# The per-sequence turns of a two-layer decoder written out instead of looped, with new orders of their stages

## What was changed

The loop in `all_turns` becomes a Python loop, so that all turns stand in the program one behind the other, with constants in their waits and no branch. The four strings are replaced. `Own.enter` and `Own.leave` are no longer called. Lines from 141 on are two lower in the changed file.

```diff
@@ all_turns
-    with eng.Fori(0, TURNS - 1) as it:
-        own.enter(it)
+    for it in range(TURNS - 1):
         for u, ahead, name in order:
             turn[u] = it + 1 if ahead else it
             stages[name](u)
-        own.leave(TURNS - 1)
@@ VECTOR_TURN, the last line of each
-1+a0v 0:s3b0 0:s3b1 1+k0 0:l3b0 0:l3b1 0:a22b 1+v0 0:n4 0:xT4 1+k0l 0:a32v 0+l0 0+n0
+1:s3b1 0+k0 1:l3b0 1:l3b1 1:a22b 0+v0 1:n4 0+k0l 1:xT4 0+q1 1:a32v 1+l0 1+n0 0+q2 1+a0v 0+q3
@@ TENSOR_TURN, POOL_TURN, SCALAR_TURN: replaced in the same way
...
```

More of the change, by code:

```diff
@@ L90 @@
 TENSOR_TURN = """
[L91 to L95, removed]
@@ L96 @@
-0:mx1 0:mx2 1+a22 0+a0 1+a23 0+a1a 0+a1b 0+a1c 0+a20 0+a21 1+a3m 1+a30 1+a31 0+a22 0+a23 1+a32 1+a33 0+a3m
-0+a30 0+a31 0+a32 0+a33 1+T00 1+T01 1+a50 1+a51 1+a52 1+a53 1+a60
+1:T01 1:a50 0:tr1 1:a51 0:a7 1:a52 1:a53 0:pkk 1:a60 0:pk1 0:c10 0:c11 1:a61 0:T10 0:T11 1:kv1 0:pv1 0:pv1z
+1:tr1 1:a7 0:atr 1:pkk 0:prj 1:pk1 1:c10 1:c11 0:tr2 0:a15 1:T10 0:a16 1:T11 0:a17 1:pv1 1:pv1z 0:tr3 1:atr
+0:a19 1:prj 1:tr2 1:a15 0:pk3 1:a16 1:a17 0:memp 0:c3a0 1:tr3 0:c3a1 1:a19 0:T3a0 0:T3a1 1:pk3 0:pv3a 0:pv3az
@@ L98 @@
+0:c3b0 1:memp 0:c3b1 1:c3a0 1:c3a1 0:T3b0 0:T3b1 0:pv3b 0:pv3bz 1:T3a0 1:T3a1 0:tr4 0:mx1 0:mx2 1:pv3a 1:pv3az
+1:c3b0 1:c3b1 0+a0 0+a1a 1:T3b0 0+a1b 1:T3b1 0+a1c 1:pv3b 1:pv3bz 0+a20 0+a21 1:tr4 1:mx1 1:mx2 0+a22 0+a23
+1+a0 1+a1a 1+a1b 1+a1c 0+a3m 0+a30 0+a31 0+a32 0+a33 1+a20 1+a21 1+a22 1+a23 0+T00 0+T01 1+a3m 1+a30 1+a31
+1+a32 1+a33 0+a50 0+a51 0+a52 0+a53 0+a60 0+a61 1+T00 0+kv1
 """
 SCALAR_TURN = """
-1:e3a1 0:a15s 1:h3a0 1:h3a1 1:e3b0 1:e3b1 1:h3b0 1:h3b1 0:a19s 0:qT3 1:a31s 0:e3a0 0:e3a1 0:h3a0 0:h3a1 1+a0s
@@ L101 @@
-0:e3b0 0:e3b1 0:h3b0 0:h3b1 1+v0h 1+k0h 0:a31s 0+a0s 1+qh0 1+qh1 0+v0h 0+k0h 0+qh0 0+qh1 1+e00 1+e01 1+h00
-1+h01 1+o0a 1+o0c 0+e00 0+e01 1+kvm 1+rk 0+h00 0+h01 0+o0a 1+rq 1+qT1 0+o0c 1+e10 1+e11 1+h10 1+h11 0+kvm 0+rk
-0+rq 1+a15s 0+qT1 0+e10 0+e11 0+h10 1+a19s 0+h11 1+qT3 1+e3a0
+1:h3a0 1:h3a1 0:a31s 0+a0s 1:e3b0 1:e3b1 1:h3b0 1:h3b1 0+v0h 0+k0h 1:a31s 1+a0s 0+qh0 0+qh1 1+v0h 1+k0h 0+e00
+0+e01 0+h00 1+qh0 1+qh1 0+h01 0+o0a 1+e00 0+o0c 1+e01 1+h00 0+kvm 0+rk 1+h01 1+o0a 0+rq 1+o0c 0+qT1 0+e10
@@ L104 @@
+0+e11 0+h10 0+h11 1+kvm 1+rk 1+rq 1+qT1 1+e10 0+a15s 1+e11 1+h10 1+h11 0+a19s 1+a15s 0+qT3 0+e3a0 0+e3a1
+1+a19s 0+h3a0 0+h3a1 1+qT3 0+e3b0 0+e3b1 0+h3b0 0+h3b1 1+e3a0 1+e3a1
 """
 POOL_TURN = """
-1:pq 0:rs1 0:pk 1:rs2 0:pq 1:rs3 0:rs2 0:rs3 1:rs4 1+rs0 0:rs4 0+rs0 1+rs1 1+pk
+1:rs1 1:pk 1:pq 0:rs2 0:rs3 1:rs2 1:rs3 0:rs4 0+rs0 1:rs4 1+rs0 0+rs1 0+pk 0+pq
 """
 VECTOR_TURN = """
-0:a0v 1:q1 0:k0 1:q2 1:q3 1:q4 1:ql0 1:ql1 0:v0 0:k0l 0:q1 1:s00 0:q2 0:q3 0:q4 0:ql0 0:ql1 1:s01 1:n00 1:n01
-1:l00 1:l01 0:s00 1:o0b 1:o0d 0:s01 0:n00 0:n01 1:a6v 1:kvv 1:n1 1:kvp 1:xT1 0:l00 0:l01 1:a7k 1:a7v 1:a8
@@ L111 @@
[L111 to L114, removed]
-1+a0v 0:s3b0 0:s3b1 1+k0 0:l3b0 0:l3b1 0:a22b 1+v0 0:n4 0:xT4 1+k0l 0:a32v 0+l0 0+n0
+0:q4 1:k0 0:ql0 0:ql1 1:v0 1:k0l 0:s00 0:s01 0:n00 1:q1 1:q2 1:q3 0:n01 1:q4 1:ql0 1:ql1 0:l00 0:l01 1:s00
@@ new lines @@
+0:o0b 1:s01 0:o0d 1:n00 1:n01 0:a6v 1:l00 0:kvv 0:n1 0:kvp 0:xT1 1:l01 0:a7k 1:o0b 0:a7v 1:o0d 0:a8 0:a7q
+0:s10 0:s11 1:a6v 0:l10 0:l11 1:kvv 1:n1 1:kvp 1:xT1 0:a11 1:a7k 1:a7v 0:a12 1:a8 1:a7q 0:a13 0:n2 1:s10 0:xT2
+1:s11 0:a15v 0:a15t 0:a16v 1:l10 0:a17v 1:l11 0:n3 1:a11 0:xT3 1:a12 0:a19v 1:a13 0:a19e 1:n2 1:xT2 1:a15v
+1:a15t 1:a16v 0:pk3v 1:a17v 0:mv 1:n3 1:xT3 0:s3a0 0:s3a1 1:a19v 1:a19e 0:l3a0 0:l3a1 1:pk3v 0:a22a 0:s3b0
+1:mv 0:s3b1 1:s3a0 1:s3a1 0:l3b0 0:l3b1 0:a22b 0:n4 0:xT4 1:l3a0 1:l3a1 0:a32v 0+l0 1:a22a 0+n0 1:s3b0 0+a0v
```

## The computation

```python
x = x + L0_attn(layernorm(x))         # 32 query heads, 8 key heads of 64, rotary, window 32, sinks
x = x + L0_xattn(layernorm(x), ctx)   # projections with RMS norm, 16 heads of 16
x = x + L0_ffn(layernorm(x))          # router over 64, top 8, a bias per expert
x = x + L1_attn(layernorm(x))         # 32 query heads of 8 over 8 key heads, plus a memory term
x = x + L1_xattn(layernorm(x), ctx)   # retention: scores summed over ALL sequences, then abs, max with 1
x = x + L1_ffn(layernorm(x))          # router over 8 experts, top 2, gated hidden layer of 512
```

## The kernel as it stood

| | us |
|---|---|
| median of 3 runs | 1799.27 |
| lowest and highest run | 1796.60, 1800.41 |
| the profiled execution | 1792.72 |
| its span in the profile | 1790.9 |
| PE busy | 1337.4 (75%) |
| DVE busy | 1263.8 (71%) |
| ACT busy | 657.0 (37%) |
| POOL busy | 213.6 (12%) |

### One profiled run, no edit

One profiled execution on the slowest core, in us unless ns is written; L12 is line 12 of the kernel. 1 busy time (PEld: TensorE's weight loads), 2 busy tenths in 40 slices (PEclk: granted clock), 3 DMA queues, 4 the chain that ended last, 5 costly groups with the idle time before them and its releaser, 6 DMA issues.

```text
span 1790.9 us, 37468 instructions
## 1 busy us (share of the span) xinstructions
PE 1337.4 (75%) x14566; PEld 1008.9 (56%) x14566; DVE 1263.8 (71%) x2529; ACT 657.0 (37%) x1533; POOL 213.6 (12%) x375
## 2 busy tenths in 40 slices
PE   4777877687778777877787778776877756649996
PEld 2665566556556655665556556655665544426664
DVE  5977697769776967696769676967796758743332
ACT  3334333433353334333433343235333433224432
POOL 1010001000100010001000100010000003533333
PEclk9896788678867886888788868887888668869998
DMA  9910000000000000000000000000000035223332
GB/s 318 333 59 1 20 3 1 1 19 3 1 1 19 3 1 1 19 3 1 1 20 3 1 1 19 3 1 1 8 2 1 1 125 196 103 72 57 61 60 39
DMA packets 51245, 70.82 MB, mean 40 GB/s; under 512 B 4912, under 2 KB 46576, under 8 KB 49520
## 3 DMA queue, kind: packets, MB, share of 16 engines
q1 hardware_dynamic: 43904, 58.83, 10.3%
q0 software_dynamic: 7152, 9.38, 3.2%
HBM read 34.52 MB, written 33.67 MB: 38 GB/s over the span
## 4 chain that ended last, share of the span: by engine, by line
issue 67%; PE 15%; DVE 9%; POOL 4%; ACT 2%; DMA 1%; SPq 0%; POOLq 0%; DVEq 0%
PE ps L946 12%; POOL rstd L1388 3%; POOL rstd L1387 1%; PE ps L950 1%; PE ps L495 1%; DVE experts L706 1%; ACT big L1307 1%; DVE ptf L1565 1%; PE ps L1048 1%; DMA sinkT<-in_sinkT 1%; PE ps L468 1%; DVE experts L707 0%; DVE ptf L670 0%; DVE bst L670 0%; DVE st L1644 0%
## 5 line engine op out<-in xcount | busy, mean ns | idle before, releaser
L1307 ACT ACTIVATE big<-ps,st 128x128 f32<-128x128 f32 x768 | 204.9, 406 | 205.9 <-DVE st L1646 205.9
L1048 PE MATMUL ps<-ident,big 128*128 128x128 f32 x1024 | 186.0, 350 | 34.6 <-ACT big L1307 18.2
L1565 DVE TENSOR_TENSOR ptf<-ps,ptf 128x1024 f16<-128x1024 f32 x128 | 154.5, 1221 | 67.7 <-ACT ptf L1313 66.3
L1048 PEld LDWEIGHTS ps<-ident,big 128*128 128x128 f32 x1024 | 165.0, 187 | 61.6 <-ACT big L1307 31.7
L1387 POOL TENSOR_TENSOR rstd<-mv,eps 128x1 f32<-128x1 f32 x80 | 18.3, 228 | 1261.8 <-DVE mv L1456 1261.8
L1313 ACT ACTIVATE ptf<-ps 128x1024 f16<-128x1024 f32 x128 | 130.6, 1029 | 92.8 <-PE ps L1048 92.6
L1644 DVE TENSOR_REDUCE st<-ps 128x8 f32<-128x1024 f32 x96 | 117.0, 1218 | 35.5 <-PE ps L946 35.5
L946 PE MATMUL ps<-wo,qhl 128*128 128x256 f32 x512 | 117.9, 384 | 16.2 <-DVE qhl L1570 13.9
L946 PEld LDWEIGHTS ps<-wo,qhl 128*128 128x128 f32 x512 | 94.9, 190 | 33.2 <-issue 17.4
L946 PE MATMUL ps<-experts,ptf 128*128 x312 | 100.7, 385 | 0.0
L1293 ACT ACTIVATE qhl<-big 128x1024 f16<-128x1024 f32 x32 | 33.8, 1057 | 163.3 <-DVE big L1530 160.9
(11 more groups left out here) (341 smaller groups left out, 3426.2 us busy)
## 6 DMA issues: line engine op xcount, KB each, us to landing
scratch<-blank SPq DMA_DIRECT2D x10, 1950.0 KB, 19.1
big<-in_gu SPq DMA_DIRECT2D x8, 1024.0 KB, 5.2
ptf<-scratch SPq DMA_DIRECT2D x39, 130.0 KB, 2.1
kf<-in_dn SPq DMA_DIRECT2D x8, 512.0 KB, 6.3
xin<-in_x SPq DMA_DIRECT2D x16, 128.0 KB, 2.3
cin<-in_ctx SPq DMA_DIRECT2D x16, 128.0 KB, 2.9
big<-in_wq SPq DMA_DIRECT2D x2, 1024.0 KB, 8.4
wo<-in_wo SPq DMA_DIRECT2D x1, 2048.0 KB, 13.8
```

Of the source, the lines that this page charges most:

```text
L1048: m = pe.transpose(ps_f(u, j // 4, P, (j % 4) * P), big[u][:, j * P:(j + 1) * P], ident[:])
L1307: m = f(big[u][:, c], ps_all[u][:, c], ACT.Exp, scale=scale, bias=st32[u][:, 3, j:j + 1])
L1565: S(u, tt(pt_l[u][:, c], ps_all[u][:, c], pt_h[u][:, c], ALU.subtract), f"pt{n}l{h}")
```

## Measured

Run time went down by 1.1%.

| | before | after |
|---|---|---|
| median of the runs, us | 1797.93 (4 runs) | 1775.22 (4 runs) |
| lowest and highest | 1795.26, 1800.41 | 1773.99, 1779.26 |
| ratio, 95% interval | | 0.9885, 0.9869 to 0.9901 |
| the profiled execution (span) | 1792.72 (1790.9) | 1773.99 (1772.1) |

The change makes the kernel 1.2% faster. The forecast was 1783, so the sign and the range held and the gain was underrated by 7 to 8 us.

A forecast was written before the change was run, and what follows sets the result against it. No engine is full; PE and DVE wait for each other, so DVE's 36.8 us of waits a turn count. Gains of 14.6 less losses of 12.6 give 2.0 us, 8 times: 16 us off 1799.3, so 1783 us; range 1755 to 1808.

The forecast's parts named there:

- The loop alone: Taken branches at the loop's end: 1.2 us on DVE and 0.35 on PE, six times, 7 to 9 us.
- The search: The new stage orders: with the seam's gain included, a turn gets 2.0 us shorter, 175.5 us.
- the leader's `s10`: DVE's longest wait, 3.83 us, for the leader's scores from PE: put at 3.1 us, 0.7 less.
- the follower's `T3b1`: Follower's stage behind one more leader product on PE and later ACT exponentials: 1.5 us a turn lost, between 0 and 1.96.
- half rate: PE, idle some 6 us between the leader's T00 and T01, then runs at half clock: 3.1 us a turn lost.
- the leader's bare second half attention: Leader's second half attention without the follower's small stages in its gaps: 3.5 us a turn lost, between 0 and 6.
- `n0` to `a0v`: Leader's trip with one 1.3 us stage in between, PE busy with follower scores: 1.5 us a turn lost.
- The rival of no change: Chance 0.08: a turn is a circle of trips between engines, so waits are given back one for one.
- Start 0: The part ahead of the repeating turns was forecast to change by 0 us.
- code that streams in too slowly: Rival, chance 0.04, slower: engines run out of straight code, some 3 us each time; PE's list is 2.5 times as long.
- The last turn, 2.0: The final turn has most of the same gaps, so it was counted as 2.0 us shorter like the others.
- Half rate decides, slower: Rival, chance 0.14: half clock on PE reaches the turn's longest trip, a turn 1.6 us longer, 1812 us.

The follow-up runs named there:

- e1: The four old order strings in the changed kernel, turns written out without the loop: 1784.8 us, ratio 0.9948 to the kernel before.
- e2: The four new order strings in the kernel before, with its loop kept: 1839.2 us, ratio 1.0257 to the kernel before.
- e6: e1 with, on VectorE alone, the leader's q1 ahead of the follower's a32v and its k0l ahead of the follower's xT4: 1789.0 us, ratio 0.9945.
- e15: e5 with the two VectorE swaps of e6 made the other way round: 1769.9 us, ratio 0.9852 to the kernel before.
- e8: Changed kernel plus 28 filler matmuls of 512 columns on TensorE behind the leader's T00, results overwritten: 1775.7 us, ratio 0.9899 to the kernel before.
- e5: Changed kernel with the ten scratch-clearing transfers issued two a turn in turns 0 to 4, not all at the start: 1762.9 us, ratio 0.9825.
- e9: New orders with one engine alone looped, the others written out: VectorE looped 1796.0 us (ratio 0.9988), TensorE looped 1805.2 us (1.0048).
- e7: Kernel before, loop and old orders kept, with the scratch clear issued two transfers a turn in turns 0 to 4: 1826.3 us, ratio 1.0154.
- e13: Old orders written out, as in e1, with the scratch clear issued two transfers a turn in turns 0 to 4: 1785.3 us, ratio 0.9936.

## Afterwards

### Why the prediction was right or wrong

**The loop alone, 7 to 9 us: right.** e1 gained 9.3 (a turn 1.8, put at 1.2 for the seam). A caution: this is its price with the seams of the old orders. With the new ones it is some 65 us (spans of e2 and of the kernel after, 1837.4 and 1772.1), since both seams moved to bare places. The step costed the seam where it was, not where the new strings would put it; the change takes the loop out, so this did not enter the sum.

**The search, 0.8 us a turn beyond the seam (2.0 in all): undersized.** Measured: 3.5 in all, of which the search has 1.7 (175.7 to 174.0). On single waits the prices were often close: the leader's `s10` 3.1 forecast and 2.66 measured, the follower's `T3b1` 1.5 and 1.52, half rate 3.1 and 0.73 + 1.99 = 2.7, the leader's bare second half attention 3.5 and the following in VectorE's timeline:

```profile
712.37 1.23 DVE L1563 TENSOR_TENSOR ptf<-ps,ptf 128x1024 f16<-128x1024 f32 x1 [0.93 <-ACT ptf L1311]
714.45 0.26 DVE L1651 RECIPROCAL st<-ps 128x16 f32<-128x16 f32 x1 [0.86 <-PE ps L944]
717.30 0.41 DVE L1459 TENSOR_SCALAR xn<-xr,mv,rstd 128x256 f32<-128x256 f32 x1 [0.71 <-POOL rstd L1386]
718.55 0.42 DVE L1581 COPY xT<-ps 128x256 f32<-128x256 f32 x1 [0.84 <-PE ps L969]
```

that is 3.3. **The step that failed is the one from prices to a sum**, "14.6 us" less "12.6 us". It takes each wait as a quantity of its own. e6 took 1.9 us away (1.39 at `acc`, 0.53 at `xT`, priced at 2.4) and got 1.93 back at the follower's `kf`; e15 brought the wait on `acc` back and its turns grew by 0.6 us at most; e8 took the half rate away, priced at 3.1, and won nothing. `n0` to `a0v`, priced 1.5, came to 0.2, with 2.04 at `kf` right behind it. The rival of no change had the mechanism: "a gap closed at one place opens at the next". It was wrong only for the orders as a whole. As sets the new orders are worth 1.7 us a turn over the old ones, both written out; no run assigns this to single moves, and why it is 1.7 and not 0.8 stays open.

**Start 0: wrong.** It cost part of 8.6 us in the kernel after, and e5 shows 12.8 us that the start would give without the clear. This is near the rival "code that streams in too slowly", which I gave 0.04 and excluded by the last turn. The last turn has no clear beside it. Stalls of that size are seen in the first turn only, and that late program text is their cause is argued, not shown.

**The last turn, 2.0: undersized.** It is 7.4 us shorter. Some 2.3 of this is `q1` behind the cut, and what else is work for a next turn that isn't there. Second part 0: it is 1.1 us longer, right within 0.1%.

So 8 x 2.0 = 16 met 18.8 us in the profiled executions by two errors against each other: 12 more from the turns (21.1 + 7.4 against 16), and 8.6 + 1.1 back at both ends. That the sum came so near is in part luck.

**Half rate decides, slower: wrong for this change.** The half rate is there behind the idle 7.65 us, and its removal in e8 shortens no turn. With a seam in the new orders (e9), turns come in lengths some 3 us apart along with the clock; which of the two sets the other is not shown.

### What to carry to other kernels

A list of waits, each with its price, tells where an order is bare, but the prices do not add up: between engines that hand work back and forth, test a set of moves as a whole. A loop's seam costs by what stands behind it and by the DMA traffic at that moment (us a turn: 1.8 with the old orders, 2.9 and 5.2 for one engine with the new ones, 7.0 with the old ones under a clear, by e7 and e13), so a search that ignores the seam has to go with straight code. For large transfers that nobody needs yet, try another time than the start: spreading them over the turns gave 12 us to the new orders written out, nothing to the old ones written out, and took 30 from the looped kernel.

### What the runs showed of the hardware that was not expected

- Behind a taken branch VectorE's wait on "issue" grew with DMA traffic: 2.8 us in a turn without a clear, and 6.2 us under one (241 GB/s in the 20 us around it, e7).
- With the DMA engines full at the start, straight code stood still too: 4.55 us against 1.36 on TensorE among short matmuls of 64 columns (after, e5). In the later turns under the clear the longest such stall is 1.3 us (e5).
- Equal work on TensorE was busy 132.6, 136.7 and 141.0 us in turns of 174.1, 177.6 and 180.7 us, with a mean granted clock of 0.79, 0.77 and 0.73 (e9, VectorE looped).
